# Expert tiles of graphs 0 to 4 ahead of graph 7, in one block, with rounds of 5, 2 and 1 graphs

## The edit

The two blocks become one, and most of the file is written anew for that. Graphs 0 to 6 run first, then a stretch of 27 tiles (round 0: graphs 0 to 4), then graph 7, then a stretch of 26 tiles (round 1: graphs 5 and 6, 15 tiles; round 2: graph 7, 11 tiles). The buffers of the expert part lie over buffers of the graph part that are dead at the time. Graph 5's places and graph 6's routing are done in the first stretch, graph 7's in the second. Graph 7's adjacency is converted in the first stretch and right behind it; its product z*h goes from GpSimd to VectorE. A tile's output is made by two operations of 128x512 where four of 128x256 were, and the final sums go into x itself. The core of the diff:

```diff
-ROUND_GRAPHS = (3, 3, 2)
+ROUND_GRAPHS = (5, 2, 1)
...
+        STRETCH = [(0, FIRST_TILE[1]), (FIRST_TILE[1], M)]
+        LATE = {s: LAST - 1 + s for s in range(2)}
...
+        PADS_AT = {1: {FIRST_TILE[1] - 3: range(E)}, 2: {FIRST_TILE[1] + 9: (0, 1, 2), FIRST_TILE[1] + 10: (3, 4, 5), FIRST_TILE[1] + 11: (6, 7)}}
+        SUMS_AT = {0: ('G', 1), 1: ('G', 2), 2: ('F', 31), 3: ('F', 36), 4: ('F', 46)}
+        CONVERT_AT = (18, 19, 20, 21)
...
+            def pads(r):
+                sp.wait_ge(tab_done, r + 1)
+                sp.wait_ge(scattered, 16 * TOP * T * FIRST_GRAPH[r + 1])
...
+            pads(0)
+            for e in range(E):
+                pad(0, e)
+            for n in steps(0):
+                step(0, n)
...
+            for n in steps(1):
+                for r in PADS_AT:
+                    for e in PADS_AT[r].get(n, ()):
+                        if e == 0:
+                            pads(r)
+                        pad(r, e)
+                step(1, n)
...
             def graph(b):
...
+                    if b >= 2:
+                        scatter(b - 2, min(3 * l, T), min(3 * l + 3, T))
...
+            for b in range(LAST):
+                graph(b)
+            scatter(LAST - 2, 0, 4)
+            scale(LAST - 1)
+            scatter(LAST - 2, 4, T)
+            scatter(LAST - 1, 0, T)
+            for q in (0, 1):
+                gather(q, 0, T)
+            gather(2, 0, CT)
+            scale(LAST)
+            gather(2, CT, T)
+            gather(3, 0, T)
+            scatter(LAST, 0, T)
+            for q in range(4, B):
+                gather(q, 0, T)
...
+                    y = Y[p].rearrange("p h (t s d) -> p (h t) s d", t=2, s=2)
+                    dve.wait_ge(down, m + 1)
+                    need(dve, y_stored[p], 16 * (m // 2))
+                    nc.vector.tensor_tensor(yo[p][:, :, :], y[:, :, 1, :], b2_all[:, bass.ds(expert[m], 1), :].to_broadcast([P, CT, P]),
+                                            ALU.add).then_inc(y_biased, 1)
+                    dve.wait_ge(y_biased, m + 1)
+                    nc.vector.tensor_tensor(yo[p][:, :, :], y[:, :, 0, :], yo[p][:, :, :], ALU.add).then_inc(yo_made, 1)
...
+                if i in (-1, 0):
+                    residual(late, i + 1, TRF)
+                if i == 1:
+                    norm(late)
+                if i == 5:
+                    gates(late, TRF)
+                if i == 7:
+                    places(late, TRF)
...
+            for b in range(LAST):
+                graph(b)
+            for n in steps(0):
+                step(0, n)
+            graph(LAST)
+            for n in steps(1):
+                step(1, n)
```

More of the change, by code:

```diff
@@ L21 @@
 STG = 4
-def f32(ap):
-    return ap.bitcast(F32)
[L28 to L32, removed]
 E = 8
@@ L45, with f32, need, round_at @@
 FIRST_TILE = [sum(TILES[:r]) for r in range(ROUNDS + 1)]
+M = FIRST_TILE[-1]
 SPARE = E * REG
 RS = SPARE + CH
-def round_of(b):
-    return 0 if not isinstance(b, int) else sum(b >= g for g in FIRST_GRAPH[1:ROUNDS])
+LAST = B - 1
+def f32(ap):
+    return ap.bitcast(F32)
+def need(eng, sem, value):
+    if value > 0:
+        eng.wait_ge(sem, value)
+def round_of(b):
+    return sum(b >= g for g in FIRST_GRAPH[1:ROUNDS])
+def round_at(m):
+    return sum(m >= f for f in FIRST_TILE[1:ROUNDS])
+def chunk_no(b, l, c):
+    return 6 * b + 2 * l + c
@@ new lines, in turn_numbers, with both, routing @@
+def turn_numbers():
+    order = [("in", 0, 0), ("in", 0, 1)]
+    def both(kind, b):
+        order.extend([(kind, b, 0), (kind, b, 1)])
+    def routing(b):
+        both("last", b)
+        both("result", b)
+        order.extend([("scores", b, 0), ("count", b, 0)])
+    for b in range(LAST):
+        if b >= 2:
+            order.append(("count", b - 2, 0))
+        if b >= 1:
+            both("last", b - 1)
+        both("mid0", b)
+        both("mid1", b)
+        if b >= 1:
+            both("result", b - 1)
+        both("in", b + 1)
+        if b >= 1:
+            order.append(("scores", b - 1, 0))
+    order.append(("count", LAST - 2, 0))
+    routing(LAST - 1)
+    both("mid0", LAST)
+    both("mid1", LAST)
+    routing(LAST)
+    return {use: i for i, use in enumerate(order)}
@@ new lines, with turn, __init__, new @@
+TURN = turn_numbers()
+def turn(kind, b, c=0):
+    return TURN[(kind, b, c)]
+class Memory:
+    def __init__(self, nc):
+        self.nc = nc
+        self.top = (nc.sbuf_base + 31) // 32 * 32
+        self.where = {}
+    def new(self, name, shape, dt=F32):
+        size = 2 if dt == BF16 else 4
+        for s in shape[1:]:
+            size *= s
+        self.where[name] = self.top
+        self.top += (size + 31) // 32 * 32
+        return self.nc.alloc_sbuf_tensor_at(name, shape, dt, offset=self.where[name])
+    def over(self, name, shape, dt, below, at=0):
+        self.where[name] = self.where[below] + at
+        return self.nc.alloc_sbuf_tensor_at(name, shape, dt, offset=self.where[name])
@@ L504, in graphs @@
[L504 to L516 removed]
+        mhalf = sb("mhalf", [P, T])
+        slots = sb("slots", [P, B * T * TOP], I32)
@@ new lines, in gnn_ffn @@
+        earlier = sb("earlier", [P, P], BF16)
+        sc = sb("sc", [P, T, E])
+        r_st = mem.over("r_st", [P, T, 6], F32, "sc")
+        beats = sb("beats", [P, T, E, E], BF16)
+        ties = sb("ties", [P, T, E, E], BF16)
+        before = sb("before", [P, E, E], BF16)
+        sel = sb("sel", [P, T, E])
+        sel_bf = sb("sel_bf", [P, T + 1, E], BF16)
+        offset = sb("offset", [P, E])
+        pos = sb("pos", [P, T, E])
+        rank = mem.over("rank", [P, T, E], F32, "pos")
+        region = sb("region", [P, T, E])
@@ L610, in is_last @@
[L610 to L626 removed]
+        tr_full = sem("tr_full")
@@ new lines, in gnn_ffn @@
+        tr_free = sem("tr_free")
+        r_stats = sem("r_stats")
+        r_mv = sem("r_mv")
+        r_scale_in = sem("r_scale_in")
+        r_scale = sem("r_scale")
+        r_xr = sem("r_xr")
+        gate = sem("gate")
+        placed = sem("placed")
+        rows_made = sem("rows_made")
+        scattered = sem("scattered")
+        tab = sem("tab")
+        tab_done = sem("tab_done")
+        padded = sem("padded")
+        w1_in = sem("w1_in")
+        w2_in = sem("w2_in")
+        w_high = sem("w_high")
@@ new lines, in gnn_ffn @@
+        w_low = sem("w_low")
+        b1_in = sem("b1_in")
+        b2_in = sem("b2_in")
+        row_step = sem("row_step")
+        y_rows_made = sem("y_rows_made")
+        xg_in = [sem(f"xg_in{i}") for i in range(2)]
+        xt_full = sem("xt_full")
+        x_hi = sem("x_hi")
+        x_lo = sem("x_lo")
+        w1_set = sem("w1_set")
+        u_full = sem("u_full")
+        g_made = sem("g_made")
+        g_his = [sem(f"g_his{c}") for c in range(HC)]
+        g_los = sem("g_los")
+        down = sem("down")
@@ new lines, in gnn_ffn, with of, hidden @@
+        y_biased = sem("y_biased")
+        yo_made = sem("yo_made")
+        y_stored = [sem(f"y_stored{i}") for i in range(2)]
+        got_in = [sem(f"got_in{i}") for i in range(2)]
+        sum_step = sem("sum_step")
+        summed = sem("summed")
+        out_stored = [sem(f"out_stored{i}") for i in range(2)]
+        passed_by = {e: sem(f"passed_{e}") for e in ("sp", "pool", "act", "dve", "pe")}
+        def of(table, m):
+            return table[0:1, m:m + 1]
+        def hidden(l, what):
+            return what[0] if l == 0 else what[1]
@@ L649, in _, with rows @@
[L649 to L658 removed]
+            def rows(b, t):
+                need(sp, a_made, 8 * b + t - STG + 1)
+                sp.dma_start(stage[:, t % STG, :], av[b, t, :, :]).then_inc(stage_in[t % STG], 16)
@@ new lines, in store @@
+            def store(q):
+                sp.wait_ge(summed, 2 * q + 2)
+                sp.dma_start(out.rearrange("b (t p) d -> b p t d", p=P)[q, :, :, :], x2_tile(q, 0, T)).then_inc(out_stored[q % 2], 16)
+            for t in range(T):
+                rows(0, t)
+            for b in range(LAST - 1):
+                for t in range(T):
+                    rows(b + 1, t)
+                if b == 0:
+                    sp.dma_start(x2[:, 2 * T:B * T, :], x.rearrange("b (t p) d -> p (b t) d", p=P)[:, 2 * T:B * T, :]).then_inc(x_in[2], 16)
@@ new lines, in _ @@
+            sp.wait_ge(a_made, 8 * LAST)
+            sp.dma_start(w1_raw, W1.rearrange("e d h -> d e h")).then_inc(w1_in, 16)
+            sp.dma_start(w2_raw, W2.rearrange("e (c h) d -> h e c d", h=P)).then_inc(w2_in, 16)
+            sp.dma_start(b1_all[:, :], b1.rearrange("e (c j) -> j (e c)", j=P), allow_slow_non_contiguous=True).then_inc(b1_in, 16)
+            sp.wait_ge(tables_made, 4)
+            for r in range(ROUNDS):
+                sp.dma_start(sorted_x[r][SPARE:RS, :].rearrange("(p t) d -> p t d", p=P),
+                             zeros[:, :, :].to_broadcast([P, CT, P])).then_inc(padded, 16)
@@ new lines, in _ @@
+            pads(0)
```

(288 more changed lines are left out.)

1507 lines of the change are left out of this document (488 added, 1019 removed).

## The computation

```python
A = (adj != 0).astype(x.dtype)                 # adj: [8, 1024, 1024] int32
h = layernorm(x)
for i in range(3):
    m = einsum('bnd,de->bne', h, weight[i])
    aggr = einsum('bst,bsd->btd', A, m)
    h = gru_cell(aggr, h, w_ih, w_hh, b_ih, b_hh)
x = x + h
z = layernorm(x)
_, idx = top_k(z @ Wg + bg, 2)                 # 2 of 8 experts for each node
mask = one_hot(idx, 8).sum(axis=-2)
y = einsum('teh,ehd->ted', gelu(einsum('td,edh->teh', z, W1) + b1), W2) + b2
out = x + einsum('ted,te->td', y, mask)
```

## Where the time went without the edit

| | |
|---|---|
| median of 3 runs | 791.73 us (790.21 to 792.51) |
| profiled execution: time, span | 792.26 us, 790.5 us |
| busy PE, DVE, ACT, POOL | 660.0, 616.0, 388.6, 385.8 us |
| mean granted TensorE clock | 0.937 |
| scatters (L202), 128 | 135.5 us, 1059 ns each |
| gathers (L1226), 128 | 127.5 us, 996 ns each |
| DMA | 97.64 MB, mean 124 GB/s |

### Its profile

The page is one execution under the profiler, slowest core; times in us unless marked ns, Lnnn a source line. Parts: engine busy times, 40 slices in busy tenths (PEclk is TensorE's granted clock), DMA queues, the critical chain, the costliest instruction groups (busy, mean ns, idle before and its releaser), DMA issues. The chain is left out here.

```text
span 790.5 us, 12453 instructions
## 1 busy us (share of the span) xinstructions
PE 660.0 (83%) x3549; PEld 550.9 (70%) x3549; DVE 616.0 (78%) x1426; ACT 388.6 (49%) x676; POOL 385.8 (49%) x380
## 2 busy tenths in 40 slices
PE   3899999999999999999999863898889979997000
PEld 2677788787787887887887652787789868886000
DVE  4578878978879879889787855799899969999211
ACT  2236355374373373473553432776677746775000
POOL 3014132365554663664664734320447761677764
PEclk9999999999999999999999985999999989999555
DMA  9215504124132241241143313244746695575422
GB/s 299 103 54 175 173 27 160 41 82 145 60 127 81 74 153 45 70 175 47 50 147 97 105 43 102 79 141 134 219 146 191 182 261 161 167 208 168 117 73 60
DMA packets 62050, 97.64 MB, mean 124 GB/s; under 512 B 7689, under 2 KB 33951, under 8 KB 61983
## 3 DMA queue, kind: packets, MB, share of 16 engines
q1 hardware_dynamic: 42032, 74.21, 28.6%
q0 software_dynamic: 8192, 16.79, 7.9%
q10 hardware_dynamic: 11758, 5.84, 2.7%
HBM read 63.26 MB, written 33.55 MB: 122 GB/s over the span
## 5 line engine op out<-in xcount | busy, mean ns | idle before, releaser
L202 POOL DMA_INDIRECT sorted_x<-xr,rows_now x128 | 135.5, 1059 | 82.5 <-DVEq L329 46.3
L1226 POOL DMA_INDIRECT got<-sorted_y,y_rows x128 | 127.5, 996 | 72.2 <-issue 39.4
L711 POOL TENSOR_TENSOR zh<-zt,hT 128x512 f32<-128x512 f32 x48 | 63.2, 1316 | 189.6 <-ACT zt L802 189.6
L986 PE MATMUL bank<-A,hN_hi 128*128 128x512 f32 x384 | 154.7, 403 | 0.0
L986 PE MATMUL bank<-A,hN_lo 128*128 128x512 f32 x384 | 151.4, 394 | 0.0
L1435 PE MATMUL bank<-A,g_hi 128*128 x424 | 104.2, 284 | 1.0 <-DVE g_lo L1345 1.0
L1435 PE MATMUL bank<-A,g_lo 128*128 x424 | 103.7, 282 | 0.0
L790 ACT ACTIVATE ag_hi<-bank 128x512 fp32r<-128x512 f32 x48 | 28.6, 596 | 115.0 <-PE bank L986 114.9
L1435 PEld LDWEIGHTS bank<-A,g_hi 128*128 128x128 f32 x424 | 81.1, 191 | 5.4 <-issue 2.9
L986 PEld LDWEIGHTS bank<-A,hN_hi 128*128 128x128 f32 x384 | 72.6, 189 | 17.4 <-DVE hN_lo L876 2.0
L1419 PE MATMUL bank<-xT_hi,w 128*128 128x512 f32 x212 | 83.4, 434 | 0.0
(11 more groups left out here) (179 smaller groups left out, 1449.2 us busy)
## 6 DMA issues: line engine op xcount, KB each, us to landing
stage<-in_adj_dram SPq DMA_DIRECT2D x64, 512.0 KB, 4.0
xg<-sorted_x SPq DMA_DIRECT2D x53, 256.0 KB
sorted_y<-yo SPq DMA_DIRECT2D x53, 256.0 KB, 2.4
sorted_x<-zeros SPq DMA_DIRECT2D x27, 256.0 KB
out_dram<-fo ACTq DMA_DIRECT2D x8, 512.0 KB
sorted_x<-xr,rows_now POOLq DMA_INDIRECT x128
got<-sorted_y,y_rows POOLq DMA_INDIRECT x128
x<-in_x_dram ACTq DMA_DIRECT2D x2, 512.0 KB, 7.7
```

The source lines that it names most:

```text
L202: self.nc.gpsimd.indirect_dma_start(out=self.sorted_x[round_of(b)], out_offset=bass.IndirectOffsetOnAxis(ap=self.rows_now[:, t, k:k + 1].b ...
L711: nc.gpsimd.tensor_tensor(zh[c][:, :], zt[c][:, :], hidden(l, hT)[:, c, :], ALU.mult).then_inc(zh_done, 1)
L986: ins = nc.tensor.matmul(AG[c][:, :], h[:, t, :], A[g][:, t, CH * c:CH * c + CH], start=(t == 0 and h is hidden(l, hN_hi)), stop=(t == T - ...
L1226: nc.gpsimd.indirect_dma_start(out=got[p][:, t, j, :], out_offset=None, in_=sorted_y[r], in_offset=bass.IndirectOffsetOnAxis(ap=y_rows[:, ...
```

## A guess before measuring

TensorE bounds graphs and, with VectorE, tiles; GpSimd alone the end. Graph 6 at 409, plus 27, 12, 111, 2: 561; graph 7, 54: 615; plus 17, 107, 24: 763; tail 31: 794 us, 8 in 10 between 772 and 810.

## Timing with the edit

New time over old: 1.0533, so slower.

The kernel takes 835.41 us after the change (median of 4 runs, 828.98 to 837.65), against 792.12 us before: 1.0533 times as long, with a 95% interval of 1.0468 to 1.0598. The profiled execution took 837.65 us, its span is 835.9 us, 45.4 us longer than the span before. The work is nearly the same: PE is busy 672.9 us (660.0 before), DVE 613.2 (616.0), POOL 379.1 (385.8). What grew is the time in which PE has nothing to do, and the time it runs at the lower of its two clock levels (mean granted clock 0.910, before 0.937).

The account below looks back on a forecast made before the run.

Parts of the forecast that it names:

- the second wait: At tile 39, in the second tile stretch: TensorE waits for graph 7's scatters, pads and loads, an estimated 24 us.
- slower: Whole kernel after the change: slower than before, chance 0.49, against faster 0.39 and same 0.12.
- the two waits: TensorE waiting for sorted rows: 27 us from graph 6 to the first tile, and 24 us at tile 39.
- 4.1 us a tile: Both tile stretches: 27 tiles at 4.1 us make 111 us, and 26 tiles 107 us.
- The tail: End of the kernel: only 16 gathers can wait for the last tile, so it falls from 61 to about 31 us.
- The first tile: Seam after graph 6: it starts some 27 us behind its graph, where it was 16.
- the price: Seam after graph 6: last scatter to padded table took 17 us before, the load 4 to 6 us more.
- Tile 39: Second stretch: graph 7's scatters, behind gathers on GpSimd, come later than TensorE needs this tile, by an estimated 24 us.
- Graph 7 without routing: Between the two tile stretches: graph 7 takes 54 us, ending at 615 us.
- Filling: Start of each tile stretch: filling the pipeline takes 12 us in the first and 17 us in the second.
- Graph 6 was to end at 409 us: End of the first graph part: graph 6 ends at 409 us, the start of the sum.
- the first wait: Between graph 6 and the first tile: graph 4's last scatters, padded table and load put 27 us there.

## Looking back

### Why the prediction was wrong in size

The measured outcome has one main cause: TensorE (PE) waits for tile loads, and the loads wait for scatters and pads. These waits grew from 10.1 to 58.3 us, and the kernel from 792 to 835 us. With the pads no longer waiting for the scatters, and graph 4's scatters done in graph 6's first two layers, nothing left out, the waits fell to 16.7 us and the time to 796.92 us, 38.5 of the 43.3 us back. With graph 4's scatters moved alone it was 820.82 us; with graph 7's tiles reading rows that were ready, and their pads left out, 812.10 us; with both of these 798.32 us. Of the remaining 5 us no run shows the cause. In the run of 796.92 us the chain that ends last is GpSimd's: 16 scatters and 64 gathers behind graph 7's row numbers, issued from 680.5 to 789.4 us with 5 us of stops, so the 8.6 us that are left of the second wait can cost it no more than these stops.

The prediction was 794 us, hardly off the time before, with slower as the likeliest outcome at 0.49. What made the kernel slow, the two waits, stood in its sum at about their size; what failed is the terms of the sum that were taken as known, above all 4.1 us a tile. Its points:

- The tail was to fall from 61 to about 31 us: right. From the last tile's products to the end it was 61.2 us, now 32.6, with 18 GpSimd issues in place of 40.
- The first tile was to start some 27 us behind its graph, where it was 16. It is 24.5 us, where it was 15.7, and the order is as told: four scatters behind graph 6's last product, then eight pads, then a load. But the price, 17 us from the last scatter to the padded table, was read from the wrong row, and that the size fits is luck (see below).
- Tile 39 was to wait an estimated 24 us for graph 7's scatters: right in size, 26.2 us. One link was wrong: the scatters were not held back by the gathers ahead of them. The gathers were done at 700.0 us and GpSimd then sat idle for 1.4 us until VectorE had made graph 7's row numbers. Norm, scores and ranks, spread over tile steps, set that time. The rest of the chain was as told.
- Graph 7 without routing was to take 54 us: right, 52.8.
- The other terms of the sum failed, by 42 us in all. The tiles at 4.1 us: 27 tiles and draining were put at 113 us and took 125.1 (460.4 to 585.5); 26 tiles of the second stretch were put at 107 and took 121.1 without the wait (656.0 to 803.3, less 26.2). Filling, from a stretch's first transposes to its first down products, was put at 12 and 17 us and took 18.5 and 17.7. Graph 6 was to end at 409 us and ended at 417.4. These are 26.2, 7.2 and 8.4 us, together 41.8; the waits, graph 7 and the tail together missed by 0.1.

On the price of the first wait: what starts at 476.6 us in the kernel before is its second block, on SyncE, GpSimd and VectorE at once, and not the first load behind the pads. The eight pads had been written from 445.6 to 455.9 us, beside graph 7 and ahead of the last scatter of that block (458.7 us). From SyncE's timeline of the kernel before:

```profile
445.62 10.31 SPq L462 DMA_DIRECT2D sorted_x<-zeros  x8
476.64 0.37 SPq L1173 DMA_DIRECT2D b_raw<-in_L_ffn_b_dram  x1
478.32 18.11 SPq L1184 DMA_DIRECT2D xg<-sorted_x  x5
```

After the change the last scatter ends 6.1 us behind graph 6, the pads begin 2.4 us later and take 10.4, the load is issued 2.8 us behind them, and its rows are in use after 2.8 more: 24.5 us. So the kernel before hid the pads of its first round, and the new order put them on PE's path.

A part of the miss has nothing to do with the change. The same terms laid out for the kernel before (409 to graph 6's end, 58 for graph 7, 16 to the first tile, 12 filling, 53 tiles at 4.1, 61 for the tail) make 773 us, 17 less than its span of 790.5. The whole old phase took 232 us from its first down products to its last (497.3 to 729.3) for 53 tiles, 4.4 each and 15 us more than the sum has; its filling took 14.5 us, not 12.

Why those terms were too small, from rows of the trace. First, the tile rate came from 40 us late in the old tile phase (660 to 700 us), where no routing ran beside the tiles. In the new kernel the first seven tiles of the first stretch took 39.6 us, and eight in the second 50.8; later tiles took 4.2 and 3.9 us. Each stretch begins with the residual, norm, scores and ranks of the graph just finished, and PE's longest wait among these early tiles, 5.2 us in each stretch, is for the normalised rows of that graph; before, such work stood at the start of a tile phase once, now twice. That it is the whole reason is not shown: no run took it out.

Second, the filling. Behind the first wait it ran at a granted clock of 0.50, the 1.2 GHz level; a tile's four transposes took 1.12 us there and 0.60 at 462 us. But the filling before ran at 0.51 too, and took 14.5 us, so the clock does not make the difference between 14.5 and 18.5:

```profile
482.80:497.30 14.50, 9.51 (x32) 7.61 (x33) 7.56 (x11) 5.98 (x9) 9.39 (x8) 0.51 0.24 73
```

What is new is a wait of 4.3 us for VectorE, which works out graph 5's places between the first tiles, and which itself begins only at 445.3 us, behind the load of a bias that SyncE issues after the pads. The wait of 4.0 us for the residual stood in the old filling as well, with 4.28 us. From the kernel after:

```profile
445.33 0.69 DVE L1011 TENSOR_TENSOR ag_lo<-banks,ag_hi 128x512 fp32r<-128x512 f32 x1 [21.60 <-DMA b_all<-in_L_ffn_b_dram]
...
447.70 1.09 PE L1104 MATMUL banks<-ident,hT 128*128 128x128 f32 x4 [4.34 <-DVE offset L804]
...
456.19 1.09 PE L1104 MATMUL banks<-ident,hT 128*128 128x128 f32 x4 [4.00 <-DVE x L750]
```

Third, the splitting of the expert weights into high and low parts, 7 us of VectorE, now stands in graph 6's last layer, where it stood in graph 7's. That graph's end was 8 us later than assumed, and graph 7's shorter time, 52.8 us where it took 57.7, gives 5 of them back. No run moved the splitting alone.

On the clock: the granted clock is 0.50 in the 24.5 us in which PE did nothing, still 0.50 in the next 18.5 us, in which it was busy 10.1, and 0.95 and 1.00 late in the two stretches. The Trainium skill's page "TensorE: Matmul & The Clock Gate", section "What's actually happening", says that the throttled level is the default, and that activity releases it. The trace agrees.

### What to carry to other kernels

Before work is moved ahead of its old place, write down for each of its inputs the last instruction that makes it, on whichever engine, and the whole chain from there to the first use; here a tail shortened by 29 us was paid for with 48 us of waits on such chains. A step in the chain that doesn't need the one before it (zeros written to rows that no scatter touches) should not wait for it: moving that one wait gave 31.5 us. Take a rate for a sum from the whole phase, its start included, not from the steadiest stretch of it: 53 tiles at 4.1 us make 217 us, and the phase took 232. And lay the sum out for the kernel before first: here it would have come out 17 us short of a time that was known.

### What was not expected of the hardware

GpSimd's scatter issues and products took two to three times as long while VectorE subtracted one SBUF tile of 128x2048 from another. From the timeline of the kernel after:

```profile
400.46 2.29 DVE L895 TENSOR_TENSOR A<-w_raw_all,A 128x2048 fp32r<-128x2048 f32 x1
400.85 2.73 POOL L525 DMA_INDIRECT sorted_x<-xr,rows_now  x1 [0.30 <-issue]
403.88 0.96 POOL L525 DMA_INDIRECT sorted_x<-xr,rows_now  x1 [0.30 <-issue]
406.72 2.29 DVE L901 TENSOR_TENSOR A<-w_raw_all,A 128x2048 fp32r<-128x2048 f32 x1
406.85 3.29 POOL L512 TENSOR_TENSOR zh<-zt,hT 128x512 f32<-128x512 f32 x1 [2.00 <-ACT zt L658]
```

The scatter that met the first subtraction took 2.73 us and ended 0.83 us after it; the next took 0.96. The product z*h, 1.27 us at 416.9 us, took 3.29 beside the second subtraction. The Trainium skill's page "SBUF — State Buffer", section "Who interferes with whom", says that a VectorE instruction with two SBUF inputs contends with a GpSimd instruction that reads SBUF, and calls the shared port pair an exclusive lock. The trace agrees, and shows it for an indirect DMA's issue as well. The kernel before has the same: its scatter issue at 455.70 us, beside such a subtraction, took 2.73 us. The two together are 3.8 us more of GpSimd's time; what that cost graph 6 no run shows.
